# Mask stage of a graph layer: one-hots of row numbers and of rows made for two supersteps in one VectorE operation each

## The edit

In `hots`, the two compares of 128x2048 row numbers become one of 128x4096, after waits for both loads and for the later of the two gathers that read the buffer; it counts 2 on the semaphore. In `lo_hots`, the two compares of 2048 elements become one of 4096, with the constant operand broadcast over the pair; it too counts 2.

```diff
                 def hots(p_, v):
                     for u in range(2):
                         dve.wait_ge(lo_loaded[u], (L * TP + p_ + 1) * 16)
-                        wait(dve, gathered[0], L * T + p_ * 2 + u - 3)
-                        dve.tensor_scalar(q_hot[L][:, v, u, :], q_bc[:, u, :], pid[:, 0:1], None, ALU.is_equal).then_inc(one_hot_ready[0], 1)
+                    wait(dve, gathered[0], L * T + p_ * 2 - 2)
+                    dve.tensor_scalar(q_hot[L][:, v, :, :].rearrange("p u e -> p (u e)"), q_bc[:, :, :].rearrange("p u e -> p (u e)"), pid[:, 0:1], None, ALU.is_equal).then_inc(one_hot_ready[0], 2)
...
                 def lo_hots(p_, v):
-                    for u in range(2):
-                        t = p_ * 2 + u
-                        wait(dve, sums_added, L * T + t - 3)
-                        dve.tensor_tensor(lo_hot[L][:, v, u, :, :], iota16[:, :, :],
-                                          lof[:, bass.ds(t * CT, CT)].unsqueeze(1).to_broadcast([P, P, CT]), ALU.is_equal).then_inc(lo_one_hot_ready, 1)
+                    wait(dve, sums_added, L * T + p_ * 2 - 2)
+                    dve.tensor_tensor(lo_hot[L][:, v, :, :, :], iota16[:, :, :].unsqueeze(1).to_broadcast([P, 2, P, CT]),
+                                      lof[:, bass.ds(p_ * 2 * CT, 2 * CT)].rearrange("p (u k) -> p u k", u=2).unsqueeze(2).to_broadcast([P, 2, P, CT]), ALU.is_equal).then_inc(lo_one_hot_ready, 2)
```

## What the kernel has to compute

```python
def _denoise_gcn_layer(x, row, col, noise, nbW, nbb, selfW, selfb, attW, attb):
    f1 = x[row]
    f2 = x[col]
    h1 = jax.nn.relu(f1 @ nbW + nbb)
    h2 = jax.nn.relu(f2 @ selfW + selfb)
    log_alpha = jnp.concatenate([h1, h2], axis=1) @ attW + attb
    u = jnp.clip(noise, EPS_NOISE, 1.0 - EPS_NOISE)
    gate = jax.nn.sigmoid(jnp.log(u) - jnp.log1p(-u) + log_alpha)
    mask = jnp.clip(gate * (ZETA - GAMMA) + GAMMA, 0.0, 1.0)[:, 0]
    rowsum = jax.ops.segment_sum(mask, row, num_segments=N_NODES) + EPS_DEG
    d_inv_sqrt = jnp.clip(rowsum ** (-0.5), 0.0, 10.0)
    vals = mask * d_inv_sqrt[row] * d_inv_sqrt[col]
    msg = vals[:, None] * f2
    return jax.ops.segment_sum(msg, row, num_segments=N_NODES)
```

## Where the time went without the edit

| | |
|---|---|
| time, median of 3 (lowest to highest) | 5665.64 us (5664.9 to 5666.88) |
| the profiled execution: its time, its span | 5668.84 us, 5667.1 us |
| VectorE (DVE) busy | 5132.4 us, 91% |
| TensorE (PE) busy | 3982.8 us, 70% |
| ScalarE (ACT) busy | 2508.2 us, 44% |
| GpSimd (POOL) busy | 1165.2 us, 21% |
| row compares of the first layer's mask stage (L1164) | start from 1807.6 to 2502.7 us |
| row compares of the second layer's mask stage (L1164) | start from 3725.3 to 4426.3 us |

### Its profile

The page is one execution under the profiler, slowest core; times in us unless marked ns, Lnnn a source line. Parts: engine busy times, 40 slices in busy tenths (PEclk is TensorE's granted clock), DMA queues, the critical chain, the costliest instruction groups (busy, mean ns, idle before and its releaser), DMA issues. The chain is left out here.

```text
span 5667.1 us, 162410 instructions
## 1 busy us (share of the span) xinstructions
PE 3982.8 (70%) x56036; PEld 3597.1 (63%) x56036; DVE 5132.4 (91%) x10844; ACT 2508.2 (44%) x5126; POOL 1165.2 (21%) x1562
## 2 busy tenths in 40 slices
PE   2777777777587888873555579978888445554777
PEld 2666666666455888872544468868888344443776
DVE  8999999999953999988999989979999799998888
ACT  2666666666423555542555511145555245554000
POOL 0000000000000333330000067723333100000776
PEclk6776777777655555556677789965555577777999
DMA  3000000000132777657999989967766589997999
GB/s 76 0 0 0 0 0 0 0 0 0 16 9 107 230 233 234 232 167 242 329 330 331 322 321 379 376 227 232 233 230 231 147 294 328 331 330 278 385 382 347
DMA packets 428684, 1120.70 MB, mean 198 GB/s; under 512 B 206962, under 2 KB 212707, under 8 KB 428023
## 3 DMA queue, kind: packets, MB, share of 16 engines
q1 hardware_dynamic: 316700, 549.97, 31.6%
q0 software_dynamic: 65856, 316.89, 14.7%
q10 hardware_dynamic: 46036, 252.74, 11.6%
HBM read 873.65 MB, written 279.36 MB: 203 GB/s over the span
## 5 line engine op out<-in xcount | busy, mean ns | idle before, releaser
L1633 PE MATMUL psG<-y_window,area 128*128 128x64 bf16 x14976 | 672.9, 217 | 777.8 <-DVE area L1281 619.8
L1633 PEld LDWEIGHTS psG<-y_window,area 128*128 128x128 bf16 x14976 | 629.2, 115 | 821.7 <-issue 502.3
L644 ACT ACTIVATE work<-iota,work 128x149 bf16<-128x149 f32 x2496 | 789.0, 406 | 0.0
L1452 PE MATMUL psG<-area,work 128*128 128x112 bf16 x2496 | 550.8, 390 | 336.0 <-DVE area L1004 336.0
L588 POOL DMA_INDIRECT work<-msg_d,widx x396 | 428.5, 1082 | 1657.9 <-issue 1634.8
L1452 PEld LDWEIGHTS psG<-area,work 128*128 128x128 bf16 x2496 | 357.2, 148 | 484.4 <-issue 338.5
L1445 PE MATMUL psG<-work,merge 128*128 128x148 bf16 x4992 | 548.2, 295 | 67.1 <-ACT work L644 67.1
L1445 PEld LDWEIGHTS psG<-work,merge 128*128 128x128 bf16 x4992 | 531.4, 132 | 89.9 <-issue 65.6
L840 ACT ACTIVATE work<-merge 128x1024 bf16<-128x1024 f32 x312 | 330.1, 1058 | 549.6 <-DVE merge L1291 549.6
L1666 PE MATMUL psG<-work,edge 128*128 128x192 bf16 x4752 | 443.6, 249 | 142.8 <-DVE edge L1316 141.2
L773 ACT ACTIVATE edge<-merge,npid 128x2048 bf16<-128x2048 uint16 x156 | 312.4, 2003 | 488.0 <-DMA merge<-crel_d 478.3
(11 more groups left out here) (274 smaller groups left out, 8092.8 us busy)
## 6 DMA issues: line engine op xcount, KB each, us to landing
msg_d<-work ACTq DMA_DIRECT2D x312, 776.0 KB, 4.7
area<-rlo_d SPq DMA_DIRECT2D x312, 512.0 KB, 4.2
merge<-crel_d SPq DMA_DIRECT2D x312, 512.0 KB, 5.0
area<-crelp_d SPq DMA_DIRECT2D x312, 512.0 KB, 5.8
y_window<-y_d SPq DMA_DIRECT2D x312, 48.0 KB, 3.8
y_d<-cur SPq DMA_DIRECT2D x7, 1008.0 KB, 3.8
y_d<-work SPq DMA_DIRECT2D x7, 1008.0 KB, 4.7
work<-msg_d,widx POOLq DMA_INDIRECT x396, 6.9
```

The costliest lines, as they stand in the source:

```text
L644: ins = act.activation(below[:, h, k, :], iota_all[:, :], ACT.Sign, bias=keyf[:, bass.ds(t * CT + k, 1)], scale=-1.0)
L1452: ins = pe.matmul(psG[:, 2 + h, 0:RECS * CT], place[:, h, :, k], spread_rec[:, h, :, :, k], start=k == 0, stop=k == CT - 1)
L1633: ins = pe.matmul(psG[:, 2 * h + k // CH, k % CH * D:(k % CH + 1) * D], col_one_hots[:, h, k * P:(k + 1) * P], y_window[:, h, m * D:(m + 1 ...
```

## On the chip

Run time went up by 1.8%.

The changed kernel takes 5768.52 us (median; 5767.5 to 5769.61) against 5665.6 us before: a ratio of 1.0181, 95% interval 1.0169 to 1.0193. It is 103 us slower.

What follows compares the result with a forecast made beforehand. The prediction took the chain through GpSimd to the weighing as the bound: at best 11 us gained, about a third of that expected, less a microsecond or two at each stage's start, giving 5663 us, between 5653 and 5671.

Steps and rivals of the forecast that it cites:

- GpSimd's chain and not VectorE alone sets the pace of the mask stage: Mask stages: reduction, ScalarE's gate, GpSimd's six small operations, then the weighing L1193 were said to set the pace.
- the merges save VectorE about 0.1 us each per pair: Low one-hots and row compares: each merge removes an operation's fixed cost, about 0.1 us of VectorE per pair.
- The 31 us: Both mask stages: 156 pairs times 0.2 us, the gain if VectorE alone set the pace, which the prediction didn't believe.
- VectorE would arrive 0.2 us earlier at the weighing of rows: Ahead of L1193: VectorE arrives 0.2 us earlier, then waits 0.2 us longer for GpSimd's last operation, L572.
- the 8.93 us of the chain: From L1193's start at 2008.21 to L572's end at 2017.14, said to hold nothing that the change shortens.
- 0.03 to 0.15 us of hand-over: From L572's end to L1193's start; a pair falls to 8.96 us at best, gaining 0.07 us, 11 us in all.
- The two starts that it cites: The weighing op L1193 starts at 2008.21 and 2017.17, cited for a pair of about 9.03 us.
- The way to slower that was named: Later row-number buffers delay loads, using up ScalarE's 0.88 us idle ahead of L787; 0.1 us per pair; slower: chance 0.12.
- a microsecond or two each: At each mask stage's start: loss expected because the first merged compare must wait for two loads.

## Review

### Why the prediction was wrong

The prediction was 5663 us, between 5653 and 5671, and 5768.52 us came out, 103 us more than before the change. The main cause is GpSimd: each of its six small operations, which clip the mask and split it into three bf16 parts, ended in the kernel before just behind the end of a VectorE operation, and the merges took two of those ends away in every pair of supersteps. Merging the row compares alone cost 41.6 us, merging the low one-hots (those of the row within the block) alone 62.1 us. Mean lengths in ns over the middle of the first mask stage (1860 to 2500 us):

| GpSimd operation | before | compares merged | low one-hots merged | both merged |
|---|---|---|---|---|
| clip (L565) | 407 | 406 | 1474 | 1472 |
| keep the mask (L566) | 854 | 854 | 211 | 209 |
| first part (L569) | 534 | 534 | 680 | 1186 |
| first rest (L570) | 545 | 1044 | 544 | 560 |
| second part (L571) | 497 | 510 | 498 | 218 |
| third part (L572) | 548 | 250 | 242 | 240 |
| sum | 3385 | 3598 | 3649 | 3885 |

Both merges add 0.50 us to these lengths, and a pair went from 9.02 to 9.57 us in that stage; most of the other 0.05 us lies between the end of the last GpSimd operation and VectorE's weighing of the rows behind it, 0.09 us in the mean before and 0.14 after. With the chain cut to three operations, and both merges kept, the kernel took 5638.21 us in place of 5768.52.

- *That GpSimd's chain and not VectorE alone sets the pace of the mask stage:* right, and more so than forecast. With the mask split left out, and so half the GpSimd operations, the kernel before fell to 5622.89 us, 45 us, without any merge.
- *That the merges save VectorE about 0.1 us each per pair:* right. The low one-hots went from two operations in 2.36 us to one in 2.28, the row compares from 1.40 us to 1.27. The 31 us that this would be worth if VectorE alone set the pace did not come out even with GpSimd's chain cut to three operations: 5638.21 us with both merges, 5622.89 with neither.
- *That VectorE would arrive 0.2 us earlier at the weighing of rows and just wait as much longer, because the chain holds nothing that the change shortens:* this is the step that failed. The chain held something that the change lengthens: the six GpSimd lengths, 3.39 us in sum before and 3.89 after. The prediction took the 8.93 us of the chain over unchanged, but most of each GpSimd length was time up to the end of a VectorE operation beside it. The trace of before showed it: the one copy of 32 elements (L566) took between 0.21 and 0.94 us there, and in the middle of both stages all six ends lay 0.06 to 0.15 us behind an end on VectorE.
- *That 0.03 to 0.15 us of hand-over leave at most 0.07 us per pair to gain:* it rested on the same reading, and the bound never came into play. The two starts that it cites for a pair of about 9.03 us lie 8.96 us apart, the shorter of two kinds of pair that alternate (9.08 and 8.96 us) about the mean of 9.02.
- *The way to slower that was named, row loads issued some 0.5 us later that eat up ScalarE's idle time, 5681 us:* the loads were issued later, 1.44 us after the start of the compare in place of 0.92, but ScalarE's idle time ahead of the gate grew from 188.5 to 445.3 us. VectorE's waits for row loads grew by 9.7 us only, about 6 and 4 us at the two stages' starts, where the prediction allowed for a microsecond or two each. The low one-hots, on which no load hangs, cost 62.1 us when merged alone; the compares 41.6 us.

The position of the ends was tested by itself. With the low one-hots in two operations as before, but cut at a quarter of their elements, ahead of GpSimd's first operation, the kernel took 5736.93 us; cut at three quarters, while that operation runs, 5673.88 us; cut in the middle, as in the kernel before, 5667.13 and 5668.29 us on the same two chips. Work and number of operations were the same.

The Trainium skill, in "SBUF — State Buffer", section "Who interferes with whom", says that VectorE and GpSimd share a port pair under an exclusive lock, and that against a VectorE operation in a two-port mode the one that issues later "fully blocks"; tensor_tensor with both inputs in SBUF and tensor_scalar in a two-port mode are among the VectorE operations that it lists as ones that can contend with GpSimd. The trace agrees as far as it goes: the clip took 0.41 us when a VectorE operation ended 0.26 us after its start and 1.47 us when the next end came 1.32 us after it. That a port is what holds it, the ends alone can't show.

The Trainium skill's "VectorE: DVE Perf Modes", section "Rules for kernel authors", advises for chained VectorE operations: "Minimize op *count*, not sems". For VectorE's own time the trace agrees, 5095.7 us busy in place of 5132.4; for the kernel, two operations fewer per pair cost 103 us, and the measurement decides.

### What to carry to other kernels

In this kernel a chain of small GpSimd operations beside a busy VectorE went at the pace of VectorE's operation ends. Where another kernel has such a chain, then, before merging or reordering VectorE's work, lay GpSimd's ends beside VectorE's and count which ends the chain uses. A small operation whose length differs between places in the trace, as the copy's 0.21 to 0.94 us here, may be waiting and not working, so its measured length should not enter a sum as a constant. And a merged operation waits for the inputs of both parts and frees their buffers only at its end: with GpSimd's chain cut to three operations, VectorE's idle time ahead of the row compares was 39 us longer with both merges than with neither, and the 33 us that the merged operations save were gone.

### What was not expected of the hardware

An end that is missed by a little costs a whole operation. In the second stage after the change, in every other pair, GpSimd's copy of the mask (L566) starts 0.33 us after the clip (L565) ends, in place of 0.22 to 0.24; it then begins behind the start of the merged row compare (timelines of VectorE and GpSimd):

```profile
4426.28 1.27 DVE L1164 TENSOR_SCALAR work<-area,pid 128x4096 bf16<-128x4096 uint16 x1
...
4426.35 1.27 POOL L566 COPY edge<-area 128x32 f32 x1 [0.33 <-POOL area L565]
```

It takes 1.27 us, where in the pair ahead it took 0.21, and VectorE's wait for the last GpSimd operation (L572) is 1.31 us in place of 0.97. Over 39 such pairs that would be 13 us, an estimate from these two pairs; the second stage grew by 50.9 us and the first by 40.3.

The end of a stage shows the other side. In the last pairs of the first stage of the kernel before, where no row or column compares are left to make, VectorE stood idle 1.22 us for L572 and a pair took 8.04 us in place of 9.02. Beside the idle VectorE, L570, L571 and L572 took 0.24, 0.21 and 0.24 us, where they take 0.55, 0.50 and 0.55 beside the compares.
